# Row statistics of two batches moved from ScalarE to VectorE, with the band building and two key copies moved

**Profile.** One profiled execution on the slowest core, in us unless ns is written; L12 is line 12 of the kernel. 1 busy time (PEld: TensorE's weight loads), 2 busy tenths in 40 slices (PEclk: granted clock), 3 DMA queues, 4 the chain that ended last, 5 costly groups with the idle time before them and its releaser, 6 DMA issues.

```text
span 649.7 us, 10408 instructions
## 1 busy us (share of the span) xinstructions
PE 500.0 (77%) x3202; PEld 343.8 (53%) x3202; DVE 487.9 (75%) x1546; ACT 415.3 (64%) x1054; POOL 209.9 (32%) x268
## 2 busy tenths in 40 slices
PE   4544756573467213578999999999999999999996
PEld 4444756573367213445565566656556655665542
DVE  2867979997999948786887877787788777656341
ACT  4999989998999767666547645554655445323210
POOL 1103614642544442133332522522432325222220
PEclk9998657656655555888999999999999999999999
DMA  8334273123113959559779588597496694664220
GB/s 298 129 129 91 73 162 132 39 93 130 66 67 72 222 119 217 133 131 192 132 165 176 136 187 164 149 180 192 109 205 158 125 183 101 135 125 98 65 60 38
DMA packets 182482, 87.36 MB, mean 134 GB/s; under 512 B 170752, under 2 KB 170752, under 8 KB 182416
## 3 DMA queue, kind: packets, MB, share of 16 engines
q1 hardware_dynamic: 182272, 86.09, 56.4%
q10 hardware_dynamic: 144, 0.52, 0.2%
HBM read 40.45 MB, written 8.39 MB: 75 GB/s over the span
## 4 chain that ended last, share of the span: by engine, by line
PE 47%; DVE 7%; SPq 3%; DMA 3%; ACT 2%; issue 1%; POOL 0%; DVEq 0%; ACTq 0%; POOLq 0%
PE pair_ps L1009 31%; PE bank L1009 8%; PE l_small L1009 3%; PE q_small L1009 3%; DVE resid L1730 2%; DVE turned_ps L1723 2%; PE turned_ps L1343 1%; SPq L1071 1%; DMA nf_lo<-nf_lr 1%; DMA nl_lo<-nl_lr 1%; SPq L1075 1%; DMA nq_lo<-nq_lr 1%; DVE resid L1646 1%; DVE gate L1744 1%; SPq L1194 1%
## 5 line engine op out<-in xcount | busy, mean ns | idle before, releaser
L324 ACT ACTIVATE compared<-keys,lower 128x256 bf16<-128x256 f32 x256 | 126.0, 494 | 8.9 <-DVE lower L715 4.7
L1009 PE MATMUL pair_ps<-base_hi,nf_hi 128*128 128x512 f16 x256 | 97.1, 379 | 2.6 <-DVE resid L1646 2.6
L1009 PE MATMUL pair_ps<-base_lo,nf_hi 128*128 128x512 f16 x256 | 97.0, 379 | 0.0
L1009 PE MATMUL pair_ps<-base_hi,nf_lo 128*128 128x512 f16 x256 | 97.0, 379 | 0.0
L564 PE MATMUL sums_ps<-ones,xn 128*128 128x1 f32 x256 | 55.7, 352 | 32.9 <-DVEq L859 25.4
L564 PEld LDWEIGHTS sums_ps<-ones,xn 128*128 128x128 f32 x256 | 55.2, 332 | 33.5 <-issue 25.9
L1272 POOL TENSOR_TENSOR resid<-resid,bias_bc 128x1024 f32<-128x1024 f32 x16 | 37.7, 2357 | 64.1 <-ACT turned_ps L1062 63.9
L1520 ACT ACTIVATE gate<-mask,coef,dcoef 128x128 f32<-128x128 uint8 x120 | 47.6, 481 | 2.1 <-PE pair_ps L1384 2.1
L324 ACT ACTIVATION_READ_ACCUMULATOR compared<-keys,lower 128x1 f32 x256 | 47.9, 187 | 0.0
L1046 POOL TENSOR_SCALAR nf_ve<-nf_mv 128x1 f32<-128x1 f32 x16 | 3.6, 228 | 122.7 <-DVE nf_mv L1041 122.6
L1009 PEld LDWEIGHTS pair_ps<-base_hi,nf_hi 128*128 128x128 f16 x256 | 25.1, 98 | 30.4 <-DVE resid L1646 4.1
(11 more groups left out here) (288 smaller groups left out, 1459.5 us busy)
## 6 DMA issues: line engine op xcount, KB each, us to landing
x_in<-in_x_dram SPq DMA_DIRECT2D x16, 512.0 KB, 4.1
x_in<-in_ctx_dram SPq DMA_DIRECT2D x16, 512.0 KB, 4.4
resid<-in_x_dram SPq DMA_DIRECT2D x16, 512.0 KB, 4.1
out_dram<-resid SPq DMA_DIRECT2D x16, 512.0 KB, 3.0
c_in<-in_ctx_dram SPq DMA_DIRECT2D x15, 512.0 KB, 5.7
c_in<-in_L_ffn_W_base_dram SPq DMA_DIRECT2D x4, 512.0 KB, 7.0
keys<-in_L_ffn_W_base_dram SPq DMA_DIRECT2D x4, 512.0 KB, 4.9
c_in<-in_ctx_dram ACTq DMA_DIRECT2D x1, 512.0 KB, 4.8
```

The source lines that it names most:

```text
L324: last = act.activation(compared[b % 2][:, u, :], keys[b % 3][:, u, :], ACT.Sign, bias=lower[b % 3][:, u:u + 1], accum_out=signs[b % 3][:, ...
L1009: last = pe.matmul(acc, w, m, start=(first and n == 0), stop=(final and n == len(pairs) - 1))
```

**Timings so far.**

| what | before |
|---|---|
| time, median of 3 | 652.12 us (651.34 to 652.12) |
| profiled execution | 651.51 us, span 649.7 us |
| TensorE busy | 500.0 us (77%) |
| VectorE busy | 487.9 us (75%) |
| ScalarE busy | 415.3 us (64%) |
| GpSimd busy | 209.9 us (32%) |

**Computes.**

```python
x = x + attention(layernorm(x), ctx)      # the stage of this case
x = x + ffn0(layernorm(x))
x = x + xattn(layernorm(x), ctx)
x = x + ffn1(layernorm(x))

# attention, per batch and position: the 154 largest of 256 context channels
mask = one_at(top_k(ctx over channels, 154))
cruc, sub = mask * xn, (1 - mask) * xn    # xn = layernorm(x)
maps = max and mean over channels of each
A1, A2 = sigmoid(relu(batchnorm(conv1d(maps, w of 2 x 7 taps))))
out = cruc * A1 + sub * A2
```

**Change tried.**

- The row statistics of x of batches 0 and 1 are made by VectorE (`bn_stats`, `bn_aggr`) in steps 0 and 1; ScalarE's sums and squares start at batch 2.
- The first band is built before the first steer. The second is built tap by tap, one in each of steps 1 to 7, between features and the interleaved steers.
- The first two key copies of batch 1 stand on ScalarE between the first and the second pass of batch 0.
- In step 0 the first aim of batch 1 comes ahead of the weight splits, of which two stand in the first place and one behind the second steer.

```diff
-        SPLIT_IN = {(0, 0): (0,), (0, 1): (1, 2), (1, 0): (3,)}
+        SPLIT_IN = {(0, 0): (0, 1), (0, 1): (2,), (1, 0): (3,)}
+
+        BY_VECTOR = 2
...
             def square_x_rows(b):
-                act.wait_ge(x_summed_up, CH * b + CH)
+                act.wait_ge(x_summed_up, CH * (b - BY_VECTOR) + CH)
...
                         count_pass(c, i)
-                if real(b):
+                    if (b, c, i) == (0, 0, 0):
+                        copy_keys(1, (0, 1))
+
+                if real(b) and b >= BY_VECTOR:
                     sum_x_rows(b)
-                if real(b + 1):
+                if real(b + 1) and b >= 1:
                     copy_keys(b + 1, (0, 1))
-                if real(b):
+                if real(b) and b >= BY_VECTOR:
                     square_x_rows(b)
...
+            def make_band(ch, taps_of):
+                if 0 in taps_of:
+                    dve.wait_ge(taps_in, 16)
+                    dve.wait_ge(const_ready, 15)
+                for t in taps_of:
...
+            def x_rows_stats(b):
+                for h in range(CH):
+                    dve.wait_ge(x_loaded[b % 2][h], 16 * (b // 2) + 16)
+                    for k in range(2):
+                        last = dve.bn_stats(x_bn[:, h, k, :], x_in[b % 2][h][:, k * HALF:(k + 1) * HALF])
+                    link(last)
+                for h in range(CH):
+                    last = dve.bn_aggr(x_mv[:, h, :], x_bn[:, h, :, :])
+                link(last)
+                if b >= 1:
+                    dve.wait_ge(x_eps, b)
+                link(dve.tensor_scalar(mean_x[:, CH * b:CH * b + CH], x_mv[:, :, 0], -1.0, None, ALU.mult))
+                dve.sem_inc(x_mean, 1)
+                dve.tensor_scalar(x_sq[:, :], x_mv[:, :, 1], float(D), None, ALU.mult).then_inc(x_stats, 1)
...
             first_aim(0)
+            make_band(0, range(TAPS))
...
                     steer_by(b, 0)
+                if b == 0:
+                    first_aim(1)
                 weights(0)
                 if real(q):
                     settle(q)
                 if real(p):
                     steer_by(p, 2)
-                weights(1)
-                if real(b + 1):
+                if b >= 1 and real(b + 1):
                     first_aim(b + 1)
+                if b == 1:
+                    x_rows_stats(1)
                 if real(q):
...
                     features(q)
-                if b == 0:
-                    make_band(0)
+                if b >= 1:
+                    make_band(1, (b - 1,))
                 if real(b) and real(p):
                     steer_beside_steer(b, p)
                 elif real(b):
                     steer_by(b, 1)
                 elif real(p):
                     steer_by(p, 3)
+                weights(1)
                 if b == 0:
-                    make_band(1)
+                    x_rows_stats(0)
                 if real(p):
                     last_pass(p)
                     put_away(p)
```

More of the change, by code:

```diff
@@ L152, in phase_channels @@
         x_sq = sb("x_sq", [P, CH], F32, scope)
+        x_bn = sb("x_bn", [P, CH, 2, 6], F32, scope)
+        x_mv = sb("x_mv", [P, CH, 2], F32, scope)
         shift = sb("shift", [P, CH], F32, scope)
@@ L644, in _ @@
             dve.tensor_scalar(ms[:, :], scale_ps[:, :], KS * KS / P, None, ALU.mult).then_inc(scale_ms, 1)
[L645 to L648, removed]
+            def make_band(ch, taps_of):
[3 more added lines that the diff above has]
+                for t in taps_of:
                     w = taps[:, ch * TAPS + t:ch * TAPS + t + 1]
                     if t == 0:
-                        link(dve.tensor_scalar(band[ch][:, :], wide[:, 0:384], w, None, ALU.mult))
+                        ins = dve.tensor_scalar(band[ch][:, :], wide[:, 0:384], w, None, ALU.mult)
                     else:
@@ L654, in make_band @@
                                                        ALU.mult, ALU.add)
[L655 to L658, removed]
+                    if t < TAPS - 1:
+                        link(ins)
+                    else:
+                        ins.then_inc(banded, 1)
+            def x_rows_stats(b):
[12 more added lines that the diff above has]
+                dve.tensor_scalar(x_sq[:, :], x_mv[:, :, 1], float(D), None, ALU.mult).then_inc(x_stats, 1)
             dve.memset(maps[:, :, :, :, :].rearrange("p a b c d -> p (a b c d)"), 0.0).then_inc(maps_clear, 1)
```

**Estimate beforehand.** The prediction took VectorE to set the pace from about 47 us. An early gain of 4.4 us less 4.2 us of taps left 0.2 us off, or somewhat more: 651.2 us, in a range of 647.5 to 655.0.

**Outcome.** About level: a run takes 0.24% less time than it did.

The changed kernel takes 649.88 us (median; 648.19 to 652.44), the kernel before 651.5 us beside it; the ratio is 0.9976, with a 95% interval of 0.9965 to 0.9987. The change is worth about 1.6 us, between 0.8 and 2.3. The profiled executions took 651.51 us before and 648.38 us after, spans 649.7 and 646.6 us; the one after is among the fastest of its twenty, so the two traces differ by more (3.1 us) than the medians (1.6).

What follows compares the result with a forecast made beforehand.

Steps and rivals of the forecast that it cites:

- an early gain of 4.4 us: First stage: the last counting pass of batch 0 ends earlier, 2.9 us from batch 1's earlier start plus a 1.48 us wait gone.
- 4.2 us given back by the taps: Steps 2 to 7, between features and steers: one tap each on VectorE, about 0.65 us plus its wait, say 0.7.
- Batch 1's first counting pass: ScalarE, first steps: it starts near 25.5 us instead of 28.39, 2.9 us earlier.
- the key copies ahead of it waited for TensorE: ScalarE: the last two key copies wait for weight transposes that ended at 22.33 us and two key transposes.
- a wait of 1.48 us later on: The wait at 37.84 us goes, as the second band is out of the way.
- slip VectorE's first steer: The first band, about 4.4 us, fits the 4.17 us hole before 16.77 us and delays that steer some 0.2 us.
- said to cost VectorE 3.6 us a batch: Row statistics on VectorE cost about 3.6 us a batch and fall into holes in which it waited.
- ScalarE's further relief buys nothing there: Steps 2 to 7: VectorE sets the pace from about 47 us, so further work taken off ScalarE gains nothing.
- its way to a slower kernel: Taps stretched to 0.9 us and one more pause of roughly 4 us: about 656 us; chance of slower 0.25.
- The feared stretching of the taps by GpSimd: Taps in steps 2 to 7: GpSimd's normalising stretches each to 0.9 us, part of the way to about 656 us.

**Why the prediction was near, and what it missed.**

The main cause of the measured 1.6 us: taking statistics and two key copies off ScalarE, and the building of the two convolution bands out of VectorE's way, in the first two steps brings VectorE's pass through the later steps forward by 5.0 us (its first write of `shut`, which comes once a step, from 50.96 to 45.96 us); most of it is then lost on VectorE itself, which sets the pace in those steps. With statistics and copies back on ScalarE the lead was 1.5 us and the kernel took 653.64 us, slower than the 651.5 of before.

- The forecast was 651.2 us in a range of 647.5 to 655.0; measured were 649.88 us. It rested on two terms, an early gain of 4.4 us and 4.2 us given back by the taps, the six steps of building the second band that were moved into the later steps.
- The gain of 4.4 us was under-sized: it is 5.0. Batch 1's first counting pass starts at 24.97 us, 3.4 earlier, where 2.9 was said; as forecast, the key copies ahead of it waited for TensorE (1.49 us), and a wait of 1.48 us later on went. The first band was said to slip VectorE's first steer (its correction of the threshold between two passes) by 0.2 us; it slipped it by 0.01. The statistics, said to cost VectorE 3.6 us a batch, took 3.4 for batch 0 and fell into holes as said.
- The taps' 4.2 us was over-sized: a tap takes 0.614 us, six 3.7. With the six left out the last write of `shut` in the loop came 3.5 us earlier, but the kernel took 648.3 us, only 1.6 to 2.5 us less, since VectorE then waits 1.17 us for ScalarE behind the last step.
- That VectorE sets the pace and ScalarE's further relief buys nothing there was right for this kernel: ScalarE's waits for VectorE rose from 4.7 to 11.7 us.
- The prediction left out of its sum the pauses in which VectorE, right behind writing a mask, stands still for nothing that the profile shows: it had one more of them only as its way to a slower kernel. In the traced executions they came to 12.4 us before and 14.5 after, still four, and at partly other steps. It also left out that one VectorE operation, stretched beside GpSimd's normalising before, would be 1.6 us shorter in all, and another, small pause of 0.9 us would go.
- So that the forecast came as near as it did is in part luck: what it left out, 2.1 us of longer pauses on the one side and 2.5 us of these two savings on the other, nearly cancels.
- The feared stretching of the taps by GpSimd didn't come (616 ns at most): in the trace no GpSimd instruction runs during any of the six. The same band, built whole in step 0, does run beside GpSimd's normalising, and its six steps took 5.53 us there instead of the 3.89 us of the first band.
- Why so large a relief moves the time so little was only half seen. It is the pauses that make VectorE the pace. They go when a block of code is taken out that redoes a mask and that VectorE jumps over in every step. With it taken out of both kernels they took 644.9 and 637.55 us, so the same change is worth 7.35 us; there the old kernel is paced by ScalarE (22.4 us a step, VectorE waiting for it in nearly every one), the changed kernel's steps take 21.7 to 22.3 us, and the lead grows from 5.35 to 8.27 us.

**What to carry to other kernels.**

Before moving work between two engines that feed each other, ask which of them paces the steps, and whether work or an unexplained pause makes it so; here pauses and moved work on the receiving engine ate most of the gain, and taking the pauses away was worth 12.3 us to a kernel to which the move gave 1.6. Work that has one free hole can be put there whole at almost no cost, as the first band was (0.01 us), if no other engine disturbs it in that place; spread over the steps of the pacing engine, each piece is paid nearly in full (3.5 of 3.7 us at the last step) until another engine takes over the pace.

**What the hardware showed that was not expected.**

Once for each of the eight batches VectorE jumps over a long block of code that redoes a mask. Behind four of these jumps it paused, for 1.7 to 4.1 us in the kernel before and 2.2 to 4.7 us in the changed one; behind the other four it didn't. With the block taken out, all pauses were gone, though the flag that decides the jump was still loaded. This took out the jump and the code it skips together, so which of the two costs the time isn't separated. In the pause of the changed kernel between 54.6 and 57.9 us, the DMA view shows one packet of the queue that fetches instructions:

```profile
q14 instruction: 1, 0.01, 0.8%
```

Such packets also come in stretches without a pause, so that the fetch is what VectorE waits for is argued, not shown. The Trainium skill ("Runtime: NRT & Kernel Launch", Instruction fetch mechanics) says that a taken branch whose target lies outside the small window of fetched code has to wait for a fetch of the target; the trace agrees with it as far as it goes: four pauses of 2.23 to 4.66 us in the changed kernel, and none without the block. The executions also spread less without the pauses, 636.79 to 638.19 us against 648.19 to 652.44, but these are 4 executions against 20.

Six steps of building a band on VectorE took 5.53 us beside GpSimd's normalising and 3.89 us alone. The Trainium skill ("SBUF — State Buffer", Who interferes with whom) states that a VectorE instruction with two SBUF inputs contends with a GpSimd instruction that reads SBUF, the two holding a shared port pair in turn; the traces agree that they cost each other time: 1.64 us on VectorE, while GpSimd's normalising took 2.90 us, against 2.36 in the changed kernel, where it had no band beside it. A small comparison on VectorE (`steps_down`, 56 elements a partition), 0.22 us otherwise, took up to 0.86 us beside the same normalising in the kernel before.
